# GpSimd clears a spare tile after the scatters of each pair of expert tiles

## The edit

A tile spare of 128 x 256 float32 is added. After the last scatter of each pair of tiles, GpSimd clears it with a memset, for the pairs 0 to 31 of 36. From the second clear on, GpSimd first waits for the semaphore count that the clear before it raised.

```diff
+    spare = sb("spare", [P, H])
+    s_apart = sem("s_apart")
+    cleared = [0]
+
+    def keep_apart():
+
+        if cleared[0]:
+            pool.wait_ge(s_apart, cleared[0])
+        pool.memset(spare[:, :], 0.0).then_inc(s_apart, 1)
+        cleared[0] += 1
+
     def send(t):
...
                                     bounds_check=TOK - 1, oob_is_err=False).then_inc(s_out[t % LOADS], 16)
             if i < tiles_of(t) - 1:
                 yield
+        if t < PAIRS - 4:
+            keep_apart()
         yield
```

## What the kernel has to compute

```python
def _L0_ffn_ref(x, gate_w, expert_w):
    scores = jnp.einsum('bsh,eh->bse', x, gate_w)
    chosen = jnp.argmax(scores, axis=-1)
    onehot = jax.nn.one_hot(chosen, gate_w.shape[0], dtype=x.dtype)
    expert_out = jnp.einsum('bsh,efh->bsef', x, expert_w)
    return x + jnp.einsum('bsef,bse->bsf', expert_out, onehot)
x = _layernorm(x + _L0_attn_ref(x, ...), axis=-1)
x = _layernorm(x + _L0_ffn_ref(x, L0_ffn_gate_w, L0_ffn_expert_w), axis=-1)
```

## The kernel as it stood

| what | us |
|---|---|
| median of 3 runs | 518.28 (517.30 to 518.81) |
| profiled execution, its own time | 519.32 |
| profiled execution, its span | 518.1 |
| PE busy | 437.6 (84%) |
| VectorE busy | 386.1 (75%) |
| GpSimd busy | 339.0 (65%) |
| ScalarE busy | 306.0 (59%) |
| sorted_rows scatters, 64 | 75.0, 1.171 each |
| out scatters, 71 | 71.0, 1.000 each |

### Profiler output for the unedited kernel

How to read it: one execution, slowest core, us unless ns; L and a number is a source line. 1 busy time by engine, 2 the same in 40 slices (tenths; PEclk the granted TensorE clock), 3 DMA queues, 4 the chain that set the end, 5 groups by cost and what they waited for, 6 DMA issues and landing times.

```text
span 518.1 us, 11167 instructions
## 1 busy us (share of the span) xinstructions
PE 437.6 (84%) x3506; PEld 333.6 (64%) x3506; DVE 386.1 (75%) x1146; ACT 306.0 (59%) x780; POOL 339.0 (65%) x451
## 2 busy tenths in 40 slices
PE   6597899999899998999999799798488778885870
PEld 4274677867768676786867585666466566664750
DVE  4637888988989989897977979598956666584450
ACT  1526257667576766857675577466457566653661
POOL 3004355366977886887678768686617777777777
PEclk9979799999999999999999899899779999997995
DMA  7441525445665355564835364735955648546821
GB/s 219 119 143 42 144 84 115 129 87 134 123 143 179 73 182 98 156 160 88 213 63 186 73 166 98 169 93 138 251 150 164 179 130 214 176 166 206 244 100 53
DMA packets 61355, 73.21 MB, mean 141 GB/s; under 512 B 17294, under 2 KB 48207, under 8 KB 61297
## 3 DMA queue, kind: packets, MB, share of 16 engines
q1 hardware_dynamic: 50624, 46.12, 33.2%
q0 software_dynamic: 8848, 25.44, 19.1%
q10 hardware_dynamic: 1824, 0.93, 0.7%
HBM read 44.19 MB, written 19.22 MB: 122 GB/s over the span
## 4 chain that ended last, share of the span: by engine, by line
PE 39%; DVE 19%; POOL 17%; issue 10%; ACT 7%; DMA 5%; SPq 1%; POOLq 0%; DVEq 0%; ACTq 0%
PE bank L619 7%; PE bank L519 6%; DVE kq_in L569 5%; POOL sorted_rows L1101 4%; PE bank L540 3%; POOL out L1367 3%; PE bank L1321 3%; DVE y L991 3%; ACT rows L1024 2%; PE both L1321 2%; DMA sorted_rows<-rows,index 2%; PE bank L1032 1%; PE bank L971 1%; POOL rms L987 1%; PE bank L1045 1%
## 5 line engine op out<-in xcount | busy, mean ns | idle before, releaser
L1101 POOL DMA_INDIRECT sorted_rows<-rows,index x64 | 75.0, 1171 | 24.7 <-issue 11.9
L1367 POOL DMA_INDIRECT out<-os,xs_token x71 | 71.0, 1000 | 21.6 <-issue 13.8
L569 DVE SCALAR_TENSOR_TENSOR kq_in<-shared,conv_w,kq_in 128x256 f32<-128x256 f32 x144 | 69.0, 533 | 12.1 <-ACT kq_in L560 12.0
L619 PE MATMUL bank<-front 128*128 128x256 f32 x256 | 64.2, 397 | 5.1 <-DVE bias_g L326 5.1
L519 PE MATMUL bank<-front 128*64 128x256 f32 x512 | 62.2, 396 | 5.2 <-DMA front<-in_w_kv 4.9
L1321 PE MATMUL bank<-shared,front 128*128 x212 | 52.0, 390 | 6.8 <-ACT rs L1344 3.6
L619 PEld LDWEIGHTS bank<-front 128*128 128x128 f32 x256 | 48.3, 198 | 13.5 <-DVE bias_g L326 5.4
L519 PEld LDWEIGHTS bank<-front 128*64 128x64 f32 x512 | 37.5, 142 | 24.5 <-DMA front<-in_hidden_t 4.9
L1321 PEld LDWEIGHTS bank<-shared,front 128*128 128x128 f32 x212 | 39.1, 194 | 13.7 <-issue 9.0
L1024 ACT ACTIVATE rows<-y,rstd 128x256 f32<-128x256 f32 x64 | 34.4, 590 | 22.4 <-POOL rstd L1018 11.6
L991 DVE SCALAR_TENSOR_TENSOR y<-bank,rms,gt 128x256 f32<-128x256 f32 x64 | 27.2, 475 | 22.6 <-ACT rows L1026 11.2
(11 more groups left out here) (214 smaller groups left out, 1209.0 us busy)
## 6 DMA issues: line engine op xcount, KB each, us to landing
front<-sorted_rows SPq DMA_DIRECT2D x71, 130.0 KB
front<-in_hidden_t SPq DMA_DIRECT2D x16, 512.0 KB, 5.7
decay<-gate_clear SPq DMA_DIRECT2D x16, 512.0 KB, 4.6
y<-in_hidden POOLq DMA_DIRECT2D x16, 512.0 KB, 5.8
q<-kq_in SPq DMA_DIRECT2D x64, 64.0 KB, 2.9
carry<-carry_rows SPq DMA_DIRECT2D x32, 128.0 KB, 3.6
hq<-hq SPq DMA_DIRECT2D x64, 64.0 KB
shared<-in_w_expert SPq DMA_DIRECT2D x2, 1024.0 KB, 10.1
```

The source lines that it names most:

```text
L569: dve.scalar_tensor_tensor(dst, raw[g][:, kind, :, tap:tap + P], conv_w[:, kind, tap:tap + 1], dst, ALU.mult, ALU.add))
L619: ins = pe.matmul(bank[:, (b % 2) * H:(b % 2 + 1) * H], xt[:, k, b * P:(b + 1) * P], w_g[:, k, :], start=k == 0, stop=k == KH - 1)
L1101: pool.indirect_dma_start(sorted_rows[:, :], bass.IndirectOffsetOnAxis(index[i2][:, b:b + 1], 0), R[:, b, :], None, bounds_check=NE * REGI ...
L1367: pool.indirect_dma_start(out[:, :], bass.IndirectOffsetOnAxis(xs_token[t % LOADS][:, i:i + 1], 0), os_[o][:, i, :], None, bounds_check=TO ...
```

## Forecast, written ahead of the run

GpSimd's unbroken scatter queue was taken to bound the kernel to its end; 32 clears at about 0.22 us each add 7.0 us, giving 525.3 us, range 521.0 to 530.5.

## Measured

The kernel now needs 1.2% more time.

| | us |
|---|---|
| kernel before, median of 10 runs | 519.83 (516.56 to 521.48) |
| changed kernel, median of 10 runs | 525.48 (522.94 to 528.61) |
| ratio | 1.0118, 95% interval 1.0083 to 1.0153 |
| profiled execution, its own time and its span | 525.60, 524.4 |

By the ratio the change costs 6.1 us (0.0118 x 519.83), with an interval of 4.3 to 8.0 us. The ratio rests on all ten runs of each kernel, whose means are 525.65 and 519.50 us. The two medians alone differ by 5.65 us.

What follows compares the result with a forecast made beforehand.

Steps and rivals of the forecast that it cites:

- GpSimd bounds the end and its queue never drains: From about 402 us to the end GpSimd issues scatters 1.28 us apart; work queued there is paid in full.
- TensorE is far from full in the tail: The stretch from 500 us holds 1.72 us of matmuls in its first 10 us and none after; GpSimd 7.57 us.
- The clear's length: Each 128x256 clear on GpSimd, read between other measured operations, was estimated at 0.25 to 0.40 us.
- Part of it hides: Between two scatters, part of a clear falls in the 0.30 us issue gap, so not all is added.
- The 0.02 us: Between two scatters, a term of 0.02 us added to the clear's 0.33 and 0.17 us, less 0.30.
- The cost of one clear: In GpSimd's queue, a clear of 0.33 us adds about 0.22 us; times 32 this is 7.0 us.
- The semaphore wait passes at once: The wait ahead of each clear is for one issued pairs earlier, so it should pass at once.
- the delayed last rows and the last table: Last sorted_rows scatters, delayed by about half the sum, move the last table and its loads; no second cost.
- The way to the other side: Clears hide wholly in the 0.30 us gap and later tiles collide less with loads; end at about 517 us.

## Review

### Why the prediction was right

The main cause of the measured outcome: the kernel ends when GpSimd has issued its last scatter, from about 390 us on its queue has no slack, and each of the 32 clears makes one step of that queue longer, by 0.18 to 0.34 us. In the traces the last scatter fell 6.6 us further behind over these clears. With the same clears in VectorE's queue the kernel took 520.00 us against 519.75, a ratio of 1.0005 (0.9982 to 1.0028); in GpSimd's queue it took 525.48 against 519.83, a ratio of 1.0118 (1.0083 to 1.0153).

Point by point:

- GpSimd bounds the end and its queue never drains: right. Paired instruction by instruction, GpSimd's starts in the changed kernel fall behind those of the kernel before only at clears, and this lag is never won back. The backlog was said to begin at about 402 us. It was there already at 391 us: the three clears ahead of 402 us cost 0.24 to 0.26 us each. With the clears after the first 17 pairs alone, the 4.19 us of lag behind the last clear were still 4.16 us at the end, 47 us later (the kernel took 523.34 us against 519.07); with those after the other 15 alone the lag grew by 2.79 us (522.98 against 519.07).
- That TensorE is far from full in the tail was said too broadly. It holds from 500 us on (1.72 us of matmuls in 10 us). From 480 to 490 us it is busy for 8.98 us, and in the 10 us after that by its records all the time, as this row of the windows of the kernel before shows (the stretch, its length, then the busy us of PE, PEld, VectorE, ScalarE and GpSimd with counts, the clock, the DMA share, GB/s), while GpSimd is at 7.56 us:

```profile
490.00:500.00 10.00, 10.00 (x53) 8.68 (x54) 6.21 (x30) 7.41 (x18) 7.56 (x9) 1.00 0.40 126
```

  7.56 us of 10 is what this queue has when it is full, since 0.30 of every 1.28 us counts as issue and not as busy: 0.97/1.28 is 0.76. Busy shares alone would point at TensorE here. What settles it is that no gap of GpSimd from 466 us on is longer than this one (0.31 us at most), and that each clear in that stretch still cost 0.18 to 0.19 us.
- The clear's length: estimated at 0.25 to 0.40 us, 0.33 used, 0.338 measured.
- Part of it hides: right. A step is 0.97 us of scatter and then the longer of 0.30 us and the clear plus 0.17 us. That gives 1.28 us at 16 columns (clear of 0.138 us), 1.48 at 256 and 1.69 at 512; measured were 1.28, 1.46 and 1.69.
- The 0.02 us that was added in 0.33 + 0.17 + 0.02 - 0.30 = 0.22 is the term that was off. The row that it was read from has 0.01 us between the end of the scatter and the small operation, and that step is 0.14 us longer than one without. In the changed kernel the clear starts 0.02 us before the recorded end of the scatter, so this term is -0.02 and not +0.02. Of a clear of 0.338 us, 0.15 us hid and 0.19 us was paid.
- The cost of one clear: 0.22 us was predicted for all. Twenty-four cost 0.18 to 0.21 us. The eight that stand before a small operation, and not before a scatter or another DMA, cost 0.25 us (six) or 0.34 us (two), because there no gap of 0.30 us stood that could hide them. Over the 24 the prediction had 0.8 us too much and over the eight 0.4 us too little, so that the sum came out better than its terms: 6.6 us against the predicted 7.0.
- The semaphore wait passes at once: right. No idle time is recorded before any of the 32 clears, and with clears of 16 columns, waits and counts kept, the kernel took 519.88 us against 519.07, a ratio of 1.0029 (0.9996 to 1.0061).
- That the delayed last rows and the last table are part of the same sum and not a second cost: right. The last scatter into sorted_rows came 3.53 us later, about half of the predicted 7.0 as it was said, and the last scatter of all 6.28 us. With the 17 clears ahead of it alone, the last scatter into sorted_rows came 4.19 us later and the last scatter of all 4.16 us.
- The way to the other side, that the clear hides wholly in the gap, is what happens with clears of 16 columns, and not with clears of 256.

The Trainium skill, GPSIMD Engine Reference, section "When to use GPSIMD", says that it is a pair of the engine's own cores that generates the descriptors of a DMA issued through it. This case's trace fits that: each scatter holds the engine for 0.97 us, and what stands behind it in the queue starts no more than 0.04 us before that is over. Which of its cores are at work the trace does not show.

The predicted time, 525.3 us, lies closer to the measured 525.48 than the steps deserve. It was counted from 518.28 us, the median of three runs; over ten runs the kernel before has 519.83. The start was 1.55 us too low and the rise, 7.0 us against the 5.65 us between the medians, 1.35 us too high, and the two cancel by luck. By the ratio the rise was 6.1 us (4.3 to 8.0).

### What to carry to other kernels

An engine that issues indirect DMAs back to back can be the bound at a busy share of 0.76: look for a queue in whose timeline nearly every gap is the same short issue gap, and count whatever is put into that queue in full, less what fits in the gap. Pair each instruction of that queue with itself in the other kernel and follow the lag; where it rises is where the time goes, and this says more than one time whose runs spread by 5 us. Small work that need not be on such an engine goes to one that has room: 32 clears of 256 columns cost 6.1 us on GpSimd and nothing that could be measured on VectorE (520.00 us against 519.75).

### What the runs showed of the hardware

- GpSimd's clear of 128 rows of float32 took 0.138 us at 16 columns, 0.338 at 256 and 0.551 at 512: 0.83 ns for each further column ((0.551 - 0.338)/256 and (0.338 - 0.138)/240 agree), above some 0.125 us. VectorE took 0.272 us for 256 columns. The Trainium skill, GPSIMD Engine Reference, section "Engine selection", calls GpSimd's operations with one input roughly as fast as the line rate and those with two inputs about half as fast as VectorE's; a clear has no input, and here GpSimd took 1.24 times as long as VectorE.
- The gap of 0.30 us between two indirect DMAs is not a fixed tax on the DMA. Behind a clear it is 0.16 to 0.18 us, whether the clear has 16, 256 or 512 columns, so about 0.15 us of independent work on the same engine is free there: clears of 0.138, 0.338 and 0.551 us lengthened a step by 0.00, 0.19 and 0.40 us.
- Before a small operation there is no such gap to hide in. Clears of 0.138, 0.338 and 0.551 us delayed it by 0.05, 0.25 and 0.46 us at most of these places, and by their whole length at two of them.
- The clear's write beside the scatters did not slow them or VectorE: the scatter's 0.97 us stayed in every run, and VectorE's statistics on a tile took 421 ns before and after.
